# Expert stages walked in chunks of 128 rows laid end to end and written out, first chunks loaded ahead

## The chip, the cores and the metric

The kernel runs on one core of a Trainium2 chip. The metric is device time in microseconds (us) of one execution. Engines go by the names of the profile: PE is TensorE's matmul, PEld its weight load, DVE VectorE, ACT ScalarE, POOL GpSimd, SP SyncE, which here only issues DMAs and waits. Kernels are compared by the median of several runs; the profile is of one more execution, of which a hardware profiler recorded every instruction.

## The reference

Activations `x` of 4 blocks of 512 tokens with 128 channels pass through eight residual stages: four cross-attentions (L0 to L3), two mixtures of experts, one receptance-mixing stage and one deep six-layer transformer. The change touches only the two mixtures of experts, M0 (behind L0) and M2 (behind L2). Before each stage the tokens are layer-normalized. Cut to what matters, an expert stage is:

```python
scores = softmax(xt @ Wg.T)                      # all tokens, E experts
w, idx = top_k(scores, TOPK)
w = w / (w.sum(-1, keepdims=True) + 1e-20)
cw = zeros((T, E)).at[arange(T)[:, None], idx].add(w)
h = silu(einsum('td,ehd->teh', xt, W1)) * einsum('td,ehd->teh', xt, W3)
out = einsum('teh,edh->ted', h, W2)
y = einsum('te,ted->td', cw, out)
```

M0 has 8 experts of 352 hidden rows with the best 2 chosen, M2 has 64 experts of 96 rows with the best 8 chosen. All experts are computed for all tokens; the combine weights `cw` are zero for those that were not chosen. Everything is float32.

## The kernel before, in words

The activations lie in on-chip memory as 128 channels by 2048 tokens. Each of five engines has its own program; the stages follow one another in each (the program for SP begins at line 1364), and semaphores order the work between them. A stage starts when the semaphore `blk` says that all four blocks of the stage ahead are done.

**Routing.** An expert stage first goes over its four blocks in a loop of three and a last block written by itself: layer norm, gate matmul (L596), softmax and top-k on DVE, four transposes of the combine weights (L605), and a copy to `cwT` by ACT (L655). For each block SP waits for `cwT`, writes it to a DRAM tensor `cw_M0` or `cw_M2` (L800), waits for that DMA to finish and tells ACT that `cwT` is free again. L613 clears the four PSUM banks of the output with matmuls of zeros; ACT then loads the table for Silu (L662).

**The walk.** Then the experts are walked. A unit of work is one chunk of hidden rows on one block of 512 tokens: a gate matmul (L627), an up matmul (L629), Silu on ACT (L670), the product on DVE (L765), the product with the combine weights, broadcast over the rows, on POOL (L791), and a down matmul (L635) that adds into the block's bank. The down matmul of a unit stands two units behind its gate and up matmuls in PE's order. Since a float32 matmul is two passes, each of these lines shows two matmuls and two weight loads a unit.

In M0 an expert's 352 rows are the chunks 128, 128 and 96, so an expert is 4 blocks x 3 chunks = 12 units, and there are 8 x 12 = 96 units. Weights of two experts are held (`ring=2`), and the loop over experts takes two a turn: 4 turns of 24 units. In M2 the rows of all 64 experts already lie end to end: 64 x 96 / 128 = 48 chunks with 4 units each, 192 units, with weights of three chunks held and 16 turns of 12 units. In each turn the order written out for PE runs to `n + 2` steps, so that the down matmuls of a turn's last two units are issued before the next turn's first gate matmul:

```python
with pe.Fori(0, c["walk"] // R) as it:
    V0 = EB[m] + it * n
    for st in range(n + 2):
```

**SP's part.** After the last block's write, SP loads for each step of the walk the gate and up weights (L809), the down weights (L810) and the combine weights (L813): one row of the DRAM tensor, 2048 tokens, broadcast to all partitions of an expert's rows. In M0 that is one DMA of 1 MB, in M2 two DMAs, since 128 rows belong to two experts (`owners`). It waits on the down matmuls (`dn_mm`) so as not to overwrite weights in use, and PE and POOL wait for the step's DMAs on a semaphore of the buffer (`dring`). All of SP's DMAs here go on one queue, q1. Ahead of M0's part SP issues all weight loads of the attentions; ahead of M2's it waits for the stage M2 and issues the deep stage's first loads (`deep_load`).

Behind the walk, L638 ends the four sums with matmuls of zeros, and DVE adds the banks to `x` (L769). The deep stage at the end is a loop over layers whose body has PE's matmuls L1010, L1017, L1050 and others.

Of the kernel before, what the change touches and what calls it, by code (L numbers as in the profile page):

```python
# [18 lines left out]
ACT = mybir.ActivationFunctionType  # L19
ALU = mybir.AluOpType  # L20
# [3 lines left out]
D = 128  # L24
# [14 lines left out]
MOE = [dict(n="M0", e=8, k=2, h=352, walk=8, ch=[128, 128, 96], ring=2, eps=1e-20),  # L39
       dict(n="M2", e=64, k=8, h=96, walk=64 * 96 // 128, ch=[128], ring=3, eps=0.0)]  # L40
# [9 lines left out]
def program(nc, A, out, x_dram, cw_dram):  # L50
    ctx = ExitStack()
    with ctx:
# [36 lines left out]
        size = [2 * sum(c["ch"]) + len(c["ch"]) * D for c in MOE]  # L89
        wmoe = at_("wmoe")  # L90
        wgu, wdn = [], []
        for z, c in zip(size, MOE):
            up = 2 * sum(c["ch"])
            wgu.append([wmoe[:, r * z:r * z + up] for r in range(c["ring"])])
            wdn.append([wmoe[0:c["ch"][0], r * z + up:(r + 1) * z] for r in range(c["ring"])])
# [6 lines left out]
        cwb = [room[:, r * TOK:(r + 1) * TOK] for r in range(4)]  # L102
# [94 lines left out]
        dring = [[ctx.enter_context(nc.semaphore(f"ld_{c['n']}_{r}")) for r in range(c["ring"])] for c in MOE]  # L197
# [11 lines left out]
        EU = [NT * len(c["ch"]) for c in MOE]  # L209
        EB = [0, MOE[0]["walk"] * EU[0]]  # L210

        def owners(m, r):

            if m == 0:
                return [(r, 0, 128)]
            h, lo = MOE[m]["h"], r * 128
# [4 lines left out]
        round_ = [c["ring"] * sum(c["ch"]) // c["h"] for c in MOE]  # L221
        LOADED = [[16 * (2 + len(owners(m, r))) for r in range(c["ring"])] for m, c in enumerate(MOE)]

# [360 lines left out]
        def moe_pe(pe, m, stage):  # L585
            c = MOE[m]
            E, ch, R = c["e"], c["ch"], c["ring"]
# [28 lines left out]
            n = R * EU[m]  # L616
            H = sum(ch)
            with pe.Fori(0, c["walk"] // R) as it:
                V0 = EB[m] + it * n
                for st in range(n + 2):  # L620
                    if st < n:
                        r, (j, k) = st // EU[m], divmod(st % EU[m], len(ch))
                        if st % EU[m] == 0:
                            pe.wait_ge(dring[m][r], (it + 1) * LOADED[m][r])
                        o = sum(ch[:k])
# [952 lines left out]
```

## Time and profile before

| | us |
|---|---|
| three runs | 3442.15, 3455.46, 3458.17 |
| their median | 3455.46 |
| the profiled execution | 3444.89 |
| its span, first to last instruction | 3443.1 |
| PE busy in the span | 3086.1 (90%) |
| PEld, DVE, ACT, POOL busy | 1722.9, 2036.1, 1579.5, 1501.9 |
| mean granted TensorE clock | 0.944 of full speed |
| DMA | 154.70 MB in 57720 packets, mean 45 GB/s |

The span counts from the first instruction to the last. Busy times of different engines overlap. Shares over the whole span average eight different stages; the two expert stages lie at 180 to 500 us and 850 to 1440 us. A number in brackets behind a row of the timeline is how long the engine had been idle ahead of it, with what ended the wait; "issue" there is a wait for nothing but the engine's own sequencer. A row of the table by stretch has its start and end, its length, for PE, PEld, DVE, ACT and POOL the busy us with the count of instructions, then the granted TensorE clock as a share of full speed, the busy share of the DMA engines, and GB/s.

### The profile page before, as it was taken

Reading aid. Unit: us, or ns where it says so; the run is one execution under the profiler, and the core shown is the slowest. Engines: PE = TensorE matmul, PEld = TensorE weight load, DVE = VectorE, ACT = ScalarE, POOL = GpSimd, SP = SyncE. Lnnn points to the kernel's source line nnn. Section 1 sums busy time; section 2 is a strip of 40 time slices with the busy share of each in tenths; the row PEclk is TensorE's granted clock in tenths of the full one; section 3 lists DMA queues with packets and bytes.
Section 4 is the critical chain, followed back from the end, with each engine's and each line's share of the span. In section 5 each row is a group of like instructions: output and inputs, shape, how many; then the busy total and the mean of one; then the engine's idle time right before and its main releaser. Section 6 shows DMA issues by size and latency. Waiting matters only on the chain. (4 is left out here: it accounts for less than half of the span.)

```text
span 3443.1 us, 94265 instructions
## 1 busy us (share of the span) xinstructions
PE 3086.1 (90%) x35940; PEld 1722.9 (50%) x35940; DVE 2036.1 (59%) x3914; ACT 1579.5 (46%) x2852; POOL 1501.9 (44%) x1277
## 2 busy tenths in 40 slices
PE   6849989689499999896999999999999999999996
PEld 4524435255244444353555555555555555555554
DVE  5742225355322222256877787777777777777783
ACT  2512225256122222254656565665566566556563
POOL 4714432122144444335544554544454455454551
PEclk8869999699699999998999999999999999999998
DMA  2011100000344444201112112111211111111110
GB/s 70 1 38 38 56 19 1 0 0 1 85 128 110 123 117 118 56 1 38 33 28 51 46 27 52 34 40 28 51 40 33 37 48 39 29 45 46 33 27 32
DMA packets 57720, 154.70 MB, mean 45 GB/s; under 512 B 13281, under 2 KB 28290, under 8 KB 49634
## 3 DMA queue, kind: packets, MB, share of 16 engines
q1 hardware_dynamic: 57314, 149.01, 17.1%
q8 instruction: 289, 4.73, 0.6%
q14 instruction: 117, 0.96, 0.1%
HBM read 95.94 MB, written 2.69 MB: 29 GB/s over the span
## 5 line engine op out<-in xcount | busy, mean ns | idle before, releaser
L1289 POOL TENSOR_TENSOR arena<-arena 128x512 f32<-128x512 f32 x384 | 488.2, 1271 | 782.7 <-DVE arena L1232 782.7
L1177 ACT ACTIVATE arena<-ps 128x512 f32<-128x512 f32 x960 | 561.1, 595 | 310.6 <-PE ps L1017 145.3
L791 POOL TENSOR_TENSOR arena<-arena 128x512 f32<-128x512 f32 (+1 forms) x288 | 364.5, 1265 | 436.7 <-DVE arena L765 405.4
L765 DVE TENSOR_TENSOR arena<-ps,arena 128x512 f32<-128x512 f32 (+1 forms) x288 | 199.0, 691 | 581.7 <-PE ps L629 579.5
L1010 PE MATMUL ps<-arena 128*128 128x512 f32 x768 | 414.1, 621 | 58.7 <-DVE arena L1232 31.7
L670 ACT ACTIVATE arena<-ps 128x512 f32<-128x512 f32 (+1 forms) x288 | 171.8, 597 | 600.8 <-PE ps L627 600.8
L1293 POOL TENSOR_TENSOR arena<-arena,rs 128x512 f32<-128x512 f32 x384 | 400.9, 1044 | 69.5 <-DVE rs L1216 69.5
L1203 DVE TENSOR_REDUCE n<-arena 128x8 f32<-128x512 f32 x384 | 256.8, 669 | 193.3 <-ACT arena L1149 193.2
L1149 ACT ACTIVATE arena<-ps 128x512 f32<-128x512 f32 x384 | 228.8, 596 | 236.0 <-PE ps L1010 235.4
L627 PE MATMUL ps<-arena 128*128 128x512 f32 (+1 forms) x576 | 296.5, 596 | 20.0 <-DMA arena<-cw_M 20.0
L635 PE MATMUL ps<-arena 128*128 128x512 f32 (+1 forms) x576 | 293.0, 596 | 8.6 <-POOL arena L791 8.6
L629 PE MATMUL ps<-arena 128*128 128x512 f32 (+1 forms) x576 | 295.8, 595 | 0.0
L1017 PE MATMUL ps<-cst,arena 128*128 128x128 f32 x1536 | 246.7, 284 | 16.9 <-POOL arena L1293 16.7
L1232 DVE TENSOR_TENSOR arena<-ps,arena 128x512 f32<-128x512 f32 x384 | 261.3, 680 | 0.0
L1228 DVE TENSOR_TENSOR arena<-ps,arena 128x512 f32<-128x512 f32 x384 | 261.2, 680 | 0.0
L1017 PEld LDWEIGHTS ps<-cst,arena 128*128 128x128 f32 x1536 | 171.7, 142 | 164.1 <-issue 107.5
L1094 PEld LDWEIGHTS ps<-arena 128*128 128x128 f32 x1536 | 180.9, 193 | 78.5 <-issue 78.4
L1026 PE MATMUL ps<-arena 128*64 128x512 f32 x768 | 210.5, 627 | 5.2 <-ACT arena L1177 3.4
L574 POOL TENSOR_TENSOR arena<-arena,rc 128x616 f32<-128x616 f32 x96 | 116.9, 1217 | 206.1 <-DVE rc L539 206.0
L1094 PE MATMUL ps<-arena 128*128 128x128 f32 x1536 | 199.1, 283 | 1.5 <-ACT arena L1177 0.8
L232 POOL TENSOR_TENSOR rstd<-var,neghalf 128x4 f32<-128x4 f32 x56 | 58.3, 1040 | 322.7 <-DVE var L268 322.7
L1254 DVE TENSOR_TENSOR arena<-ps,lrc 128x1024 f32<-128x1024 f32 x96 | 117.6, 1225 | 128.9 <-PE ps L1073 128.1
(190 smaller groups left out, 4798.3 us busy)
## 6 DMA issues: line engine op xcount, KB each, us to landing
arena<-arena SPq DMA_DIRECT2D x384, 128.0 KB, 2.5
arena<-cw_M SPq DMA_DIRECT2D x32, 768.0 KB, 5.5
arena<-cw_M SPq DMA_DIRECT2D x32, 512.0 KB, 6.1
arena<-in_Wqkv SPq DMA_DIRECT2D x36, 256.0 KB, 2.9
arena<-cw_M SPq DMA_DIRECT2D x8, 1024.0 KB, 7.8
arena<-cw_M SPq DMA_DIRECT2D x32, 256.0 KB, 5.6
arena<-in_M2gu SPq DMA_DIRECT2D x48, 128.0 KB, 2.1
arena<-in_Wlo SPq DMA_DIRECT2D x6, 512.0 KB, 3.9
```

Of the source, the lines that this page charges most:

```text
L627: pe.matmul(ps[4 + st % 2][0:ch[k], :], wgu[m][r][:, o:o + ch[k]], xna[:, j * BT:(j + 1) * BT], start=True, stop=True).then_inc(s["gu_mm"], 1)
L629: pe.matmul(ps[6 + st % 2][0:ch[k], :], wgu[m][r][:, H + o:H + o + ch[k]], xna[:, j * BT:(j + 1) * BT], start=True, stop=True).then_inc(s[ ...
L635: pe.matmul(ps[j][:, :], wdn[m][r][0:ch[k], k * D:(k + 1) * D], hid[0:ch[k], v % 3, :], start=False, stop=False, skip_group_check=True).th ...
L791: pool.tensor_tensor(hid[0:ch[k], st % 3, :], gup[0:ch[k], st % 2, :], cwb[r][0:ch[k], j * BT:(j + 1) * BT], ALU.mult).then_inc(s["hid"], 1)
L1010: pe.matmul(ps[k % 2][:, :], xs[:, at:at + TT], wqkv[:, k * HALF:(k + 1) * HALF], start=True, stop=True).then_inc(s["qk_mm"], 1)
L1017: mm = pe.transpose(bank[:, c * TT:(c + 1) * TT], uu[:, 4 * (J % 2) + k, c * 128:(c + 1) * 128], ident)
L1094: mm = pe.matmul(ps[7][:, 0:TT], wlo[:, c * 128:(c + 1) * 128], oT[:, c, :], start=(c == 0), stop=(c == 7))
L1177: act.activation(dst, src, ACT.Copy).then_inc(s["ring_ev"], 1)
L1228: dve.tensor_tensor(heads(u), heads(ps[k % 2][:, :]), cos.to_broadcast([128, 8, LD]), ALU.mult)
L1232: dve.tensor_tensor(halves(w), halves(ps[k % 2][:, :])[:, :, ::-1, :], sin.rearrange("p l (a e) -> p l a e", a=2).to_broadcast([128, 8, 2, ...
L1289: pool.tensor_tensor(u, u, ww[:, k, :], ALU.add).then_inc(s["ad"], 1)
L1293: pool.tensor_tensor(heads(u), heads(u), rs[:, p, 8 * k:8 * k + 8].unsqueeze(2) .to_broadcast([128, 8, LD]), ALU.mult).then_inc(s["rope"], 1)
```

## The change

M0's rows are laid end to end as M2's were: 8 x 352 / 128 = 22 chunks of 128, most of one expert, some of two. Both stages hold three chunks (`WRING`). The loops over the walk are gone on all five engines: every unit is written out, with constants for what were loop variables. The weights of the first three chunks are loaded early: M0's behind the loads at the head of the kernel, M2's as soon as M0's sums are done. The combine weights of the first three chunks are broadcast block by block, each piece right after the block's write to DRAM; those of later chunks as before, in whole rows. The arrays on the host are arranged to fit. Cut to its core:

```diff
-MOE = [dict(n="M0", e=8, k=2, h=352, walk=8, ch=[128, 128, 96], ring=2, eps=1e-20),
-       dict(n="M2", e=64, k=8, h=96, walk=64 * 96 // 128, ch=[128], ring=3, eps=0.0)]
+MOE = [dict(n="M0", e=8, k=2, h=352, walk=8 * 352 // 128, eps=1e-20),
+       dict(n="M2", e=64, k=8, h=96, walk=64 * 96 // 128, eps=0.0)]
+WRING = 3
...
+        wmoe = at_("wmoe").rearrange("p (r n) -> p r n", r=WRING)
+        wgu, wdn = wmoe[:, :, 0:256], wmoe[:, :, 256:384]
...
+        EB = [0, MOE[0]["walk"] * NB]
+
+        def owners(m, c):
+
+            h, lo = MOE[m]["h"], c * 128
             return [(e, max(lo, e * h) - lo, min(lo + 128, e * h + h) - lo)
                     for e in range(lo // h, (lo + 127) // h + 1)]
...
+        def loaded(m, c):
+
+            return sum(16 * (2 + len(owners(m, a)) * (NB if a < WRING else 1)) for a in range(c % WRING, c + 1, WRING))
...
         def moe_pe(pe, m, stage):
...
-            n = R * EU[m]
-            H = sum(ch)
-            with pe.Fori(0, c["walk"] // R) as it:
-                V0 = EB[m] + it * n
-                for st in range(n + 2):
...
+            n = c["walk"] * NB
+            for st in range(n + 2):
+                if st < n:
+                    r, j = st // NB % WRING, st % NB
+                    if j == 0:
+                        pe.wait_ge(dring[m][r], loaded(m, st // NB))
+                    pe.wait_ge(s["up"], SLACK + EB[m] + st - 1)
+                    pe.matmul(ps[4 + st % 2][:, :], wgu[:, r, 0:128], xna[:, j * BT:(j + 1) * BT],
+                              start=True, stop=True).then_inc(s["gu_mm"], 1)
+                    pe.matmul(ps[6 + st % 2][:, :], wgu[:, r, 128:256], xna[:, j * BT:(j + 1) * BT],
+                              start=True, stop=True).then_inc(s["gu_mm"], 1)
+                v = st - 2
+                if v >= 0:
+                    r, j = v // NB % WRING, v % NB
+                    pe.wait_ge(s["hid"], SLACK + EB[m] + v + 1)
+                    pe.matmul(ps[j][:, :], wdn[:, r, :], hid[:, v % 3, :],
+                              start=False, stop=False, skip_group_check=True).then_inc(s["dn_mm"], 1)
...
         def moe_pool(pool, m, stage):
...
+            for st in range(MOE[m]["walk"] * NB):
+                r, j = st // NB % WRING, st % NB
+                if j == 0:
+                    pool.wait_ge(dring[m][r], loaded(m, st // NB))
+                pool.wait_ge(s["up"], SLACK + EB[m] + st + 1)
+                pool.wait_ge(s["dn_mm"], SLACK + EB[m] + st - 2)
+                pool.tensor_tensor(hid[:, st % 3, :], gup[:, st % 2, :], cwb[r][:, j * BT:(j + 1) * BT],
+                                   ALU.mult).then_inc(s["hid"], 1)
+
+        def moe_weights(sp, m, c):
+            names = [("M0gu", "M0dn"), ("M2gu", "M2dn")][m]
+            r = c % WRING
+            sp.dma_start(wgu[:, r, :], A[names[0]][:, bass.ts(c, 256)]).then_inc(dring[m][r], 16)
+            sp.dma_start(wdn[:, r, :], A[names[1]][:, bass.ts(c, D)]).then_inc(dring[m][r], 16)
 
         def moe_sp(sp, m, stage):
...
-            with sp.Fori(0, NB) as b:
+            for b in range(NB):
                 sp.wait_ge(s["cwT"], SLACK + m * NB + b + 1)
                 sp.dma_start(cw_dram[m][:, block_of(b)], cwT[0:E, :]).then_inc(d["cws"], 16)
                 sp.wait_ge(d["cws"], (m * NB + b) * 16 + 16)
                 sp.sem_inc(s["cws_out"], 1)
...
+                for c in range(WRING):
+                    for who, lo, hi in owners(m, c):
+                        row = cw_dram[m][who:who + 1, block_of(b)]
+                        sp.dma_start(cwb[c][lo:hi, block_of(b)], row.to_broadcast([hi - lo, BT]))\
+                          .then_inc(dring[m][c], 16)
+            for c in range(WRING, MOE[m]["walk"]):
+
+                sp.wait_ge(s["dn_mm"], SLACK + EB[m] + (c - WRING + 1) * NB)
+                moe_weights(sp, m, c)
+                for who, lo, hi in owners(m, c):
+                    row = cw_dram[m][who:who + 1, :]
+                    sp.dma_start(cwb[c % WRING][lo:hi, :], row.to_broadcast([hi - lo, TOK]))\
+                      .then_inc(dring[m][c % WRING], 16)
...
+            for c in range(WRING):
+                moe_weights(sp, 0, c)
             moe_sp(sp, 0, M0)
+            sp.wait_ge(s["moe"], SLACK + 1)
+            for c in range(WRING):
+                moe_weights(sp, 1, c)
             sp.wait_ge(s["blk"], SLACK + NB * M2)
             deep_load(sp)
             moe_sp(sp, 1, M2)
```

The programs for ACT and DVE change in the same way: the loop goes, and the operations on parts of 128 or 96 partitions become operations on all 128.

## Rows read from the trace of the kernel before

**Rows 1.** Busy us by stretch, M0's and M2's walk (columns are told above).

```profile
244.00:500.00 256.00, 251.77 (x581) 106.83 (x582) 68.75 (x100) 57.45 (x97) 121.40 (x96) 0.99 0.11 41
...
930.00:1440.00 510.00, 501.50 (x1156) 218.45 (x1156) 133.43 (x194) 114.64 (x192) 243.05 (x192) 1.00 0.46 115
```

**Rows 2.** Timeline of PE: start us, us, engine, line, operation; M0's boundary, then M2's.

```profile
371.16 1.02 PE L627 MATMUL ps<-arena 128*128 128x512 f32 x2
...
433.67 1.02 PE L627 MATMUL ps<-arena 128*128 128x512 f32 x2
...
970.22 1.02 PE L627 MATMUL ps<-arena 128*128 128x512 f32 x2
...
990.82 1.02 PE L627 MATMUL ps<-arena 128*128 128x512 f32 x2
...
1024.13 1.88 PE L635 MATMUL ps<-arena 128*128 128x512 f32 x4
1026.44 1.13 PE L635 MATMUL ps<-arena 128*128 128x512 f32 x2 [0.43 <-POOL arena L791]
1055.73 1.88 PE L635 MATMUL ps<-arena 128*128 128x512 f32 x4
```

**Rows 3.** Timeline of all engines, from M0's last routed block to its first matmul.

```profile
232.16 0.59 ACT L655 ACTIVATE arena<-ps 8x512 f32<-8x512 f32 x1 [5.51 <-PE ps L605]
...
234.92 0.41 SPq L809 DMA_DIRECT2D arena<-in_M0gu  x1
...
236.06 0.33 SPq L813 DMA_DIRECT2D arena<-cw_M  x1
...
243.98 2.07 PE L627 MATMUL ps<-arena 128*128 128x512 f32 x2 [10.15 <-DMA arena<-cw_M]
```

**Rows 4.** Timeline of all engines, from a routed block of M2 to its first matmuls.

```profile
911.32 0.59 ACT L655 ACTIVATE arena<-ps 64x512 f32<-64x512 f32 x1 [3.11 <-PE ps L605]
...
920.00 0.47 SPq L800 DMA_DIRECT2D cw_M<-arena  x1
922.80 0.36 SPq L809 DMA_DIRECT2D arena<-in_M2gu  x1
923.35 0.35 SPq L810 DMA_DIRECT2D arena<-in_M2dn  x1
...
930.81 2.07 PE L627 MATMUL ps<-arena 128*128 128x512 f32 x2 [9.88 <-DMA arena<-cw_M]
...
937.75 1.02 PE L635 MATMUL ps<-arena 128*128 128x512 f32 x2
```

**Rows 5.** PE's waits from 940 to 1438 us: total, times, longest; the whole answer.

```profile
PE ps L635 <- POOL arena L791: 6.9, 16, 0.4
```

**Rows 6.** Landing times by line: L813 in M2's walk and at M0's start, L810 throughout.

```profile
L813 SPq DMA_DIRECT2D arena<-cw_M x90: 332/352/644, 947.8 to 1408.5; - x90
DMA to landing us min/median/max: 2.9/5.5/6.7
...
L813 SPq DMA_DIRECT2D arena<-cw_M x2: 333/333/333, 236.1 to 237.7; - x2
DMA to landing us min/median/max: 7.8/8.9/10.0
...
L810 SPq DMA_DIRECT2D arena<-in_M2dn x48: 333/351/352, 923.3 to 1407.5; - x48
DMA to landing us min/median/max: 1.8/1.9/8.9
```

**Rows 7.** DMA queues (packets, MB, share of 16 engines): 960 to 1440, 1700 to 2000 us.

```profile
q8 instruction: 1, 0.02, 0.0%
...
q8 instruction: 43, 0.70, 1.0%
```

**Rows 8.** Busy us by stretch, in the deep stage (columns as in rows 1).

```profile
1700.00:2000.00 300.00, 287.02 (x5271) 175.81 (x5270) 235.54 (x427) 182.56 (x339) 150.15 (x133) 1.00 0.17 40
```

**Rows 9.** Timeline of PE at the layer loop's branch in the deep stage.

```profile
2074.34 2.05 PE L1010 MATMUL ps<-arena 128*128 128x512 f32 x2 [4.70 <-issue]
```

More of the change, by code:

```diff
@@ L87, in program @@
         wgate = [sb(c["n"] + "gate", [D, c["e"]]) for c in MOE]
[L89 to L95, printed above, removed]
+        wmoe = at_("wmoe").rearrange("p (r n) -> p r n", r=WRING)
+        wgu, wdn = wmoe[:, :, 0:256], wmoe[:, :, 256:384]
         room = at_("room")
@@ L101, in program @@
         ots0 = room[:, 6144:8192].rearrange("p (b n) -> p b n", b=NB)
-        cwb = [room[:, r * TOK:(r + 1) * TOK] for r in range(4)]
+        cwb = [room[:, r * TOK:(r + 1) * TOK] for r in range(WRING)]
         rw = {w: sb("rw" + w, [D, D]) for w in ("r", "k", "v")}
@@ L196, in program @@
               "out", "ve0", "ve1", "ve2", "ve3", "save")}
-        dring = [[ctx.enter_context(nc.semaphore(f"ld_{c['n']}_{r}")) for r in range(c["ring"])] for c in MOE]
+        dring = [[ctx.enter_context(nc.semaphore(f"ld_{c['n']}_{r}")) for r in range(WRING)] for c in MOE]
         X0, M0, X1, RW, X2, M2, X3, Y = range(8)
@@ L586, in moe_pe @@
             c = MOE[m]
-            E, ch, R = c["e"], c["ch"], c["ring"]
+            E = c["e"]
             pe.wait_ge(s["blk"], SLACK + NB * stage)
@@ L802, in moe_sp @@
                 sp.sem_inc(s["cws_out"], 1)
-            names = [("M0gu", "M0dn"), ("M2gu", "M2dn")][m]
-            with sp.Fori(0, c["walk"] // R) as it:
-                for r in range(R):
-                    e = it * R + r
-                    sp.wait_ge(s["dn_mm"], SLACK + EB[m] + (e - R + 1) * EU[m])
-                    sp.dma_start(wgu[m][r], A[names[0]][:, bass.ts(e, 2 * H)]).then_inc(dring[m][r], 16)
-                    sp.dma_start(wdn[m][r], A[names[1]][:, bass.ts(e, nch * D)]).then_inc(dring[m][r], 16)
-                    for who, lo, hi in owners(m, r):
-                        row = cw_dram[m][bass.ds(it * round_[m] + who, 1), :]
-                        sp.dma_start(cwb[r][lo:hi, :], row.to_broadcast([hi - lo, TOK])).then_inc(dring[m][r], 16)
+                for c in range(WRING):
[10 more added lines that the diff above has]
+                      .then_inc(dring[m][c % WRING], 16)
         def rwkv_pe(pe, stage):
@@ L1538, in layout @@
     a["M0gate"], a["M2gate"] = g["L0_ffn_Wg"].T, g["L2_ffn_gate"].T
-    a["M0gu"] = np.concatenate([g["L0_ffn_W1"], g["L0_ffn_W3"]], 1).transpose(2, 0, 1).reshape(D, -1)
-    a["M0dn"] = padded(g["L0_ffn_W2"].transpose(0, 2, 1), 128)
     gate, up = np.split(g["L2_ffn_gate_up_proj"], 2, 1)
-    walk = MOE[1]["walk"]
-    a["M2gu"] = np.concatenate([gate.reshape(walk, 128, D), up.reshape(walk, 128, D)], 1).transpose(2, 0, 1)\
-        .reshape(D, -1)
-    a["M2dn"] = g["L2_ffn_down_proj"].transpose(0, 2, 1).reshape(walk, 128, D).transpose(1, 0, 2).reshape(128, -1)
+    for c, one, two, down in zip(MOE, (g["L0_ffn_W1"], gate), (g["L0_ffn_W3"], up),
+                                 (g["L0_ffn_W2"], g["L2_ffn_down_proj"])):
+        n, walk = c["n"], c["walk"]
+        a[n + "gu"] = np.concatenate([one.reshape(walk, 128, D), two.reshape(walk, 128, D)], 1)\
+            .transpose(2, 0, 1).reshape(D, -1)
+        a[n + "dn"] = down.transpose(0, 2, 1).reshape(walk, 128, D).transpose(1, 0, 2).reshape(128, -1)
     for w in "rkv":
```

76 lines of the change are left out of this document (14 added, 62 removed).

## The prediction

> **What bounds the kernel now.** I read the table by stretch first. In the walks over the experts, 244 to 500 us (M0) and 930 to 1440 (M2), TensorE is busy 251.8 of 256 us and 501.5 of 510, at a granted clock of 0.99 and 1.00; no other engine passes half of that [rows 1]. So a walk is as long as its matmuls, and only fewer matmuls or fewer gaps of TensorE shorten it.
>
> Then TensorE's own timeline, to price a unit and a gap. A unit (gate, up and down matmul of one chunk and one block) repeats: in M2, first matmul to first matmul, 8 units take 990.82 - 970.22 = 20.60 us, so **2.575 us a unit** [rows 2]. At the end of each loop iteration the gate and up matmuls run out and TensorE waits 0.43 us for POOL's product; the M2 period is 1055.73 - 1024.13 = 31.60 us for 12 units, the M0 period 433.67 - 371.16 = 62.51 us for 24. That leaves 31.60 - 12 x 2.575 = 0.70 and 62.51 - 24 x 2.575 = 0.71: **0.70 us a boundary** [rows 2].
>
> Then the start of each walk. The first matmul waits 10.15 us in M0 and 9.88 in M2, both for the broadcast of combine weights from DRAM [rows 3, 4]. The list of waits shows TensorE waiting for no DMA between 940 and 1438 us, only for POOL at the 16 drains [rows 5].
>
> **The change part by part.**
>
> *M0 in full chunks.* 8 experts of 352 rows are 2816 rows, which is 22 chunks of 128 where 24 (128, 128, 96) were walked. A 96-row chunk costs TensorE as much as a full one: the equation for M0's period, a third of it such chunks, gives the same unit. So 2 chunks x 4 blocks = 8 units go: 8 x 2.575 = **20.6 us**. TensorE sets the end here, so all of it counts.
>
> *Written out.* M0 had 4 iterations and M2 16, each ending in a drain; afterwards each stage has one. 18 x 0.70 = **12.6 us**. Lower bound: only the visible idle goes, 18 x 0.43 = 7.7. No larger end: nothing else is in the period. The other engines lose their loops too, but none of them sets the pace [rows 1].
>
> *First chunks' combine weights by block.* Before, SP finished the last block's write to DRAM, then issued weights (from 234.92) and the 1 MB broadcast (236.06), and TensorE started at 243.98 [rows 3]; that broadcast took 7.8 us to land [rows 6], so 0.12 us lies behind the landing. Afterwards three blocks' pieces have gone during routing, the weights are long in, and at 234.92 SP issues the last block's 256 KB piece. The nearest rows for its landing are the broadcasts of the steady M2 walk, at least 2.9, median 5.5, at most 6.7 us with up to 1 MB in the queue [rows 6]; the 64 KB weight loads land in 1.8 us at best [rows 6]. I take 2.9, as nothing stands ahead of this piece. M0 starts at 234.92 + 2.9 + 0.12 = 237.94, a gain of 6.0. In M2 chunk 0 has two owners, so the second piece counts, one issue of 0.55 us later (923.35): 926.37 instead of 930.81, a gain of 4.4 [rows 4]. Together **10.4 us**; with landings of 1.8 it is 12.6, with 6.7 it is 2.8. Below that: the pieces of block 3 of 4 in M2 are issued from about 914.7 (block ready at 911.9, write 2.8), six at 0.55 us, until 918.0, ahead of the next write at 920.00 [rows 4]; were they still landing 6.7 us later (924.7), that write would be 1.9 us late against 922.80. So the lower end is 2.8 - 1.9 = 0.9.
>
> A rule speaks against the cut into pieces. The Trainium skill, "SBUF — State Buffer", section "The DMA setup-cost knee", says that each transfer pays some 2 us whatever its size, and advises the largest single transfer. By its fit I estimate 2.6 us for 256 KB, so the starts would gain 11.0 instead of 10.4; the trace's 1.8 us for 64 KB agrees with the fixed part. What the rule objects to, more transfers, falls mostly on pieces whose landing nobody waits for.
>
> *What moves, and what it passes.* Six weight loads go to the head of the kernel, behind all others on SP, which next waits for M0's first routed block, a stage later; six more go behind the end of M0, where SP would wait until M2. At 0.55 us an issue that is 3.3 us of SP each, covered by the attention stages in between, cost 0; without that cover each would add the 3.3 us and a landing of about 2. The new wait on SP (end of M0) has only those loads and M2's loads behind it. The 4 (M0) or 6 (M2) pieces a block take SP 2.2 or 3.3 us; in M2 they end at 918.0, as worked out above, 2 us ahead of the next block's write, so they hold up no block; M0's are fewer.
>
> *M0's steady loads.* A chunk now needs its weights and 1 MB of combine weights every 4 units, 10.3 us, instead of every 12, 30.9. A chunk is asked for when its buffer's old one is done, 6 units or 15.5 us ahead of use. Landing took 7.8 to 10.0 us at M0's start, with the queue full [rows 6], and four issues take 2.2, so it is covered, as in M2, which runs this very scheme without a DMA wait [rows 5]. Cost 0; if landings passed 13 us, each would show behind TensorE.
>
> *Longer code.* The loop bodies stayed on chip: one packet on the instruction queue q8 in 480 us of M2. Code that runs once is fetched: 1700 to 2000 us shows 43 such packets [rows 7] for 10,541 matmuls and weight loads [rows 8], 245 each. M0 and M2 afterwards have 280 units of 12, so 3360 or about 14 packets. In 1700 to 2000 us TensorE is still busy 287 of 300 us [rows 8], so I take 0; the other end is the first rival.
>
> Here the skill has a rule to set beside the boundary. The rows: 0.70 us, which the drain explains, and one packet in all those turns. The Trainium skill, "Runtime: NRT & Kernel Launch", section "Instruction fetch mechanics", says that a taken branch to a page outside the two that are held stalls for a fetch, and that straight code streams mostly hidden. At the layer loop's branch the trace agrees, with a gap of 4.70 us [rows 9]; at the expert loops it shows none. The sum by it is the last rival.
>
> *The clock.* The first pair of each walk takes 2.07 us against 1.02 later [rows 2 to 4], half the rate, so the lower level of 1.2 GHz; in M2 this costs at most 937.75 - 930.81 - 6 x 2.575 / 3 = 1.8 us until the first down matmul [rows 4], and I take as much for M0. A shorter wait ahead might spare it: 0 to 3.6. I take 0, since the waits of the routing ahead of it stay.
>
> **Sum:** 20.6 + 12.6 + 10.4 = 43.6 us. The profiled execution took 3444.89 us (span 3443.1 and 1.8 around it) and would take 3401.3. The three runs give 3442.15, 3455.46 and 3458.17, so it stands 10.6 under their median. I subtract from the mean of all four, 3450.2: **3406.6 us**, 1.3% faster. About 0.5%, 17 us, is what a measurement can tell from no change.
>
> **The rivals.**
> - *The straight code stalls on its own fetching (slower).* Place: TensorE in the walks, packets queued among broadcasts that keep the DMA engines 46% busy [rows 1]. Price: at the layer loop's branch TensorE waits 4.70 us for nothing but its own sequencer [rows 9]. For: 1700 to 2000 us, where code streams unharmed, has these engines only 17% busy [rows 8]. Against: at 245 instructions a packet is wanted every 53 us of a walk, far above any landing time here. With 13 packets exposed 61 us are lost: 3468 us. It turns the sign from 10 exposed packets on.
> - *The start isn't earlier.* Something besides the broadcast is late: 10.4 us lost, 3417 us. For: a piece's landing is only bounded. Against: TensorE's waits name the broadcast [rows 3, 4].
> - *Every loop branch also costs a fetch.* Then 18 boundaries at 4.70 us instead of 0.70 would be worth 85 us instead of 12.6: 3334 us. Against: the periods themselves, and one packet in 480 us [rows 2, 7]. This is what the Trainium skill's runtime rule would give if these loops left their pages.
>
> **How the numbers follow.** Forecast 0.85, no earlier start 0.06, fetch stalls 0.07, branch fetches 0.02. The forecast's bounds are gains from 20.6 + 7.7 + 0.9 = 29.2 to 20.6 + 12.6 + 12.6 + 3.6 = 49.4; taken from the slowest and fastest run, 3429 and 3393. With the second rival inside it, the range of 3391 to 3430 holds 0.9 by these cases; the bounds themselves come from few rows, so I make it no narrower. Faster by over 0.5%: 0.85 + 0.06 + 0.02 = 0.93. The fetch case divides by how many packets show: 0.03 within 0.5%, 0.04 slower.
>
> **What would show it.** Right: 280 gate matmuls instead of 288 at an unchanged 0.858 us, a third of a unit; one wait for POOL in a walk instead of 4 and 16; first matmuls 4 (M0) and 5 us (M2) behind TensorE's last work of the routing; walks of about 88 x 2.575 + 1.8 + 0.70 = 229 us (M0) and 497 (M2) from the first gate to the last down matmul. Wrong: waits of TensorE for DMA or its sequencer in the middle of a walk, units longer than 2.575 us, or a first matmul still 10 us late. If the walks shrink as said and the total doesn't, the time came back behind them.

## The result and the profile after

Measured side by side, the kernel before took 3445.11 us (median of five runs, 3442.15 to 3458.17) and the changed one 3392.50 (median of five, 3385.63 to 3403.99). The ratio is 0.984, with an interval of 0.9814 to 0.9866: 1.6% faster. The prediction was 3406.6; the gain of 52.6 us is 9.0 more than the 43.6 forecast, and the base was taken 5.1 too high.

The profiled execution of the changed kernel took 3403.99 us (span 3402.2), the slowest of its five. First the walks, by stretch (columns as in [rows 1]):

```profile
250.00:480.00 230.00, 229.18 (x532) 100.86 (x531) 60.81 (x88) 52.54 (x88) 111.33 (x88) 0.99 0.34 104
907.00:1405.00 498.00, 497.54 (x1156) 219.60 (x1155) 132.86 (x192) 114.68 (x192) 242.92 (x192) 1.00 0.46 114
```

TensorE is still what a walk is made of, now 99.6% and 99.9% of it. The timeline of the changed kernel, both walks from the first cleared bank to the last down matmul (gate is L614 now, down L622, the pieces L783, the write to DRAM L777; it answers to [rows 2 to 4]):

```profile
243.21 1.91 PE L604 MATMUL ps<-zerob 128*128 128x512 bf16 x4
...
244.07 0.27 SPq L777 DMA_DIRECT2D cw_M<-arena  x1
...
245.59 1.75 SPq L783 DMA_DIRECT2D arena<-cw_M  x4
...
249.70 2.05 PE L614 MATMUL ps<-arena 128*128 128x512 f32 x2 [4.58 <-DMA arena<-cw_M]
...
253.05 1.02 PE L614 MATMUL ps<-arena 128*128 128x512 f32 x2
...
256.49 1.02 PE L622 MATMUL ps<-arena 128*128 128x512 f32 x2
...
475.36 1.88 PE L622 MATMUL ps<-arena 128*128 128x512 f32 x4
478.06 1.12 PE L622 MATMUL ps<-arena 128*128 128x512 f32 x2 [0.82 <-POOL arena L764]
...
899.85 1.91 PE L604 MATMUL ps<-zerob 128*128 128x512 bf16 x4
...
900.71 0.47 SPq L777 DMA_DIRECT2D cw_M<-arena  x1
903.04 3.00 SPq L783 DMA_DIRECT2D arena<-cw_M  x6
...
906.60 2.04 PE L614 MATMUL ps<-arena 128*128 128x512 f32 x2 [4.84 <-DMA arena<-cw_M]
...
1403.34 1.13 PE L622 MATMUL ps<-arena 128*128 128x512 f32 x2 [0.46 <-POOL arena L764]
```

From the first unit's down matmul to that of unit 86 are 475.36 - 256.49 = 218.87 us for 85 units: 2.575 each, unchanged. A walk ends once, with one wait for POOL. From the cleared banks to the first gate matmul are 249.70 - 243.21 = 6.49 and 906.60 - 899.85 = 6.75 us; before they were 12.06 and 11.80.

TensorE's waits within the walks, 256 to 480 and 915 to 1405 us: each line is the whole answer (total, times, longest).

```profile
PE ps L622 <- POOL arena L764: 0.8, 1, 0.8
...
PE ps L622 <- POOL arena L764: 0.5, 1, 0.5
```

No DMA and no "issue" is among them. The DMA queues from 907 to 1405 us (packets, MB, share):

```profile
q1 hardware_dynamic: 20374, 56.39, 45.4%
q8 instruction: 9, 0.15, 0.1%
```

The q8 packets of the trace hold 16,384 bytes each, and M2's 192 units are 192 x 12 = 2304 matmuls and weight loads of TensorE, some 256 to a packet. So TensorE's written-out code was fetched in 9 packets, and it waited for none.

To see where the rest came from I cut every profile at four events: TensorE's first clearing of the banks of M0 and of M2 (start of L604, L613 before), and the first sum of each stage on DVE (L747, L769 before). "Head" is all ahead of M0's clearing, "mid" lies between the two expert stages, "deep" runs from M2's first sum to the end. Eight profiles hold a record of only three of the four clearing matmuls (before_again, after_third, late_weights, the three shifts, both early_gate). There the cut is the start of the line's second weight load, with which the first matmul starts where both are recorded. The last column adds the four taken branches of TensorE's layer loop (a mean of a run's four is a quarter of it).

| profile | span | head | M0 | mid | M2 | deep | 4 branches |
|---|---|---|---|---|---|---|---|
| before | 3443.1 | 231.9 | 265.3 | 421.8 | 520.3 | 2003.8 | 18.8 |
| before_again | 3453.4 | 243.4 | 265.7 | 421.6 | 520.1 | 2002.4 | 18.0 |
| after | 3402.2 | 243.2 | 236.9 | 419.8 | 505.5 | 1996.8 | 15.4 |
| after_again | 3387.9 | 229.0 | 236.8 | 419.9 | 505.3 | 1996.9 | 13.9 |
| after_third | 3388.1 | 229.0 | 236.8 | 419.9 | 505.5 | 1996.9 | 14.8 |
| pad24 | 3405.2 | 228.3 | 257.0 | 420.5 | 505.2 | 1994.3 | 17.1 |
| drains | 3416.4 | 243.6 | 239.3 | 420.8 | 516.3 | 1996.4 | 14.1 |
| whole_rows | 3392.8 | 230.6 | 239.0 | 421.0 | 508.7 | 1993.4 | 14.5 |
| late_weights | 3393.4 | 230.4 | 237.0 | 423.1 | 505.9 | 1997.0 | 14.6 |
| before_shift110 | 3453.4 | 243.4 | 265.1 | 423.2 | 521.4 | 2000.4 | 13.9 |
| shift146 | 3396.1 | 230.9 | 236.8 | 420.0 | 505.3 | 2003.2 | 18.2 |
| shift64 | 3404.5 | 231.8 | 237.0 | 419.8 | 505.3 | 2010.6 | 16.6 |
| early_gate | 3380.2 | 231.8 | 231.1 | 423.0 | 499.0 | 1995.3 | 14.2 |
| early_gate_again | 3373.1 | 228.0 | 231.4 | 423.0 | 499.0 | 1991.7 | 15.0 |

Between before and after, M0 gave 28.4 and M2 14.8, so the walks gave 43.2 of the 43.6 forecast. Beside that the deep stage, which the change doesn't touch, became 7.0 shorter and mid 2.0, and the head of this one execution is 11.3 longer: 43.2 + 7.0 + 2.0 - 11.3 = 40.9, which is 3443.1 - 3402.2. Two things wanted an explanation: the deep stage's 7 us, and the head.

### The profile page after: what moved, and what is told of

It reads as the page before. It is cut to its first block, busy times and chain, and to the rows that moved or that the text cites. A ratio compares the mean times of both kernels' runs of the same rounds, so it can differ in the third digit from the quotient of the medians.

```text
span 3402.2 us, 92031 instructions
## 1 busy us (share of the span) xinstructions
PE 3070.7 (90%) x35892; PEld 1724.1 (51%) x35892; DVE 2030.8 (60%) x3906; ACT 1575.1 (46%) x2844; POOL 1491.1 (44%) x1269
## 4 chain that ended last, share of the span: by engine, by line
PE 28%; DVE 11%; issue 6%; ACT 3%; DVEq 1%; DMA 1%; POOL 0%; SPq 0%; POOLq 0%; ACTq 0%
PE ps L989 6%; PE ps L1005 4%; PE ps L1052 3%; PE ps L1029 3%; DVE lmx L1216 2%; DVE arena L1211 2%; PE ps L1073 2%; DVE lsm L1226 2%; PE ps L1063 2%; PE ps L1103 2%; PE ps L996 2%; PE ps L1091 2%; DVE arena L1207 1%; PE ps L1095 1%; ACT arena L1156 1%
## 5 line engine op out<-in xcount | busy, mean ns | idle before, releaser
L1268 POOL TENSOR_TENSOR arena<-arena 128x512 f32<-128x512 f32 x384 | 488.1, 1271 | 779.1 <-DVE arena L1211 779.1
L1156 ACT ACTIVATE arena<-ps 128x512 f32<-128x512 f32 x960 | 561.1, 595 | 311.1 <-PE ps L996 144.7
L764 POOL TENSOR_TENSOR arena<-arena 128x512 f32<-128x512 f32 x280 | 354.3, 1265 | 403.8 <-PE ps L622 271.7
L743 DVE TENSOR_TENSOR arena<-ps,arena 128x512 f32<-128x512 f32 x280 | 193.7, 692 | 543.8 <-PE ps L616 543.8
L989 PE MATMUL ps<-arena 128*128 128x512 f32 x768 | 410.2, 616 | 53.3 <-DVE arena L1211 46.4
L653 ACT ACTIVATE arena<-ps 128x512 f32<-128x512 f32 x280 | 167.2, 597 | 561.7 <-PE ps L614 561.7
L1128 ACT ACTIVATE arena<-ps 128x512 f32<-128x512 f32 x384 | 228.8, 596 | 233.9 <-PE ps L989 233.3
L614 PE MATMUL ps<-arena 128*128 128x512 f32 x560 | 288.8, 597 | 9.4 <-DMA arena<-cw_M 9.4
L616 PE MATMUL ps<-arena 128*128 128x512 f32 x560 | 287.5, 595 | 0.0
L622 PE MATMUL ps<-arena 128*128 128x512 f32 x560 | 285.8, 592 | 1.3 <-POOL arena L764 1.3
L1211 DVE TENSOR_TENSOR arena<-ps,arena 128x512 f32<-128x512 f32 x384 | 261.1, 680 | 0.0
L1207 DVE TENSOR_TENSOR arena<-ps,arena 128x512 f32<-128x512 f32 x384 | 261.1, 680 | 0.0
```

Source lines behind the costliest of these rows:

```text
L614: pe.matmul(ps[4 + st % 2][:, :], wgu[:, r, 0:128], xna[:, j * BT:(j + 1) * BT], start=True, stop=True).then_inc(s["gu_mm"], 1)
L616: pe.matmul(ps[6 + st % 2][:, :], wgu[:, r, 128:256], xna[:, j * BT:(j + 1) * BT], start=True, stop=True).then_inc(s["gu_mm"], 1)
L764: pool.tensor_tensor(hid[:, st % 3, :], gup[:, st % 2, :], cwb[r][:, j * BT:(j + 1) * BT], ALU.mult).then_inc(s["hid"], 1)
L989: pe.matmul(ps[k % 2][:, :], xs[:, at:at + TT], wqkv[:, k * HALF:(k + 1) * HALF], start=True, stop=True).then_inc(s["qk_mm"], 1)
L1156: act.activation(dst, src, ACT.Copy).then_inc(s["ring_ev"], 1)
L1207: dve.tensor_tensor(heads(u), heads(ps[k % 2][:, :]), cos.to_broadcast([128, 8, LD]), ALU.mult)
```

## The experiments

**Theories.** For the walks: the three terms of the sum, each by itself (full chunks, drains, starts); against it, that another term is larger and makes up for one that is smaller. For the deep stage: TensorE's instructions arrive in packets of 16 KB (the q8 packets above), the program ahead of the layer loop became longer, and so the loop stands elsewhere within a packet; against it, that the stage's work or loads shifted, that the granted clock differs, or that it is scatter. For the head: that the six early weight loads delay it; against it, that it differs from execution to execution in either kernel.

**The change once more, and with one term undone each.** The first four ran on one chip with the kernel before at 3441.88 (median of ten). after_again is the changed kernel as it is.

> The changed kernel once more, unedited. Theory (the two walks account for 43 us in every execution, the attention stage L0 ahead of them varies by itself with TensorE's clock, and the deep stage is some 7 us shorter for a reason of its own): walk M0 from its first cleared bank to its first sum 236.9 us and M2 507.4, both within 1 us; the deep stage (last sum of M2's to the end of the span) again about 1995 us against 2002; M0's first cleared bank anywhere from 232 to 243 us; ratio to before 0.983 to 0.987. Rival (the deep stage's 7 us is scatter too): the deep stage anywhere from 1995 to 2002. Rival (the early weight loads lengthen L0): the first cleared bank at 243 again.

3388.07 us, ratio 0.9842 (0.9825 to 0.9859). Its head is 229.0 with the same early weight loads, so these don't make the long head. Deep is 1996.9 again. M2's 505.3 is what it was in after; the 507.4 expected for it missed.

pad24 pads M0's experts with zero rows to three full chunks, so that the walk has 24 chunks again:

```diff
-MOE = [dict(n="M0", e=8, k=2, h=352, walk=8 * 352 // 128, eps=1e-20),
+MOE = [dict(n="M0", e=8, k=2, h=384, walk=8 * 384 // 128, eps=1e-20),
...
+        more = ((0, 0), (0, c["h"] - one.shape[1]), (0, 0))
+        one, two = np.pad(one, more), np.pad(two, more)
```

> The first part undone: each expert of M0 is padded with zero rows from 352 to 384, so that M0 walks 24 chunks (96 units) again, all else as changed. Theory (a unit costs 2.575 us of TensorE, 8 units 20.6): M0's walk 20.6 us longer than in the changed kernel, 257.5 from first cleared bank to first sum, M2's unchanged; total 20 us above the changed kernel, ratio to before about 0.990. Rival (a chunk of 96 real rows was cheaper, or the saved units were hidden): under 15 us longer.

M0 became 257.0 - 236.8 = 20.2 us longer, against 20.6 for 8 units. The page has the gate line at its old count:

```profile
L614 PE MATMUL ps<-arena 128*128 128x512 f32 x576 | 297.0, 597 | 8.7 <-DMA arena<-cw_M 8.7
```

Same 597 ns a matmul: the term of the full chunks is right. The timed runs went from 3407.03 (the profiled one, with a short head) to 3428.68 with a median of 3422.93, ratio 0.9939 (0.9918 to 0.9961). That is 34.9 above after_again, where 20 was expected. A long head would make up the other 15 us, but no profile of such a run was taken, and that stays open.

drains keeps the code written out but gives TensorE's order the old turns:

```diff
-            for st in range(n + 2):
-                if st < n:
+            turn = 24 if m == 0 else 12
+            for g, st in [(g, st) for g in range(0, n, turn) for st in range(g, min(g + turn, n) + 2)]:
+                if st < min(g + turn, n):
...
-                if v >= 0:
+                if v >= g:
```

> The drains put back without the loops: PE's order again lets the last two down matmuls of every 24 units of M0 and every 12 of M2 go ahead of the next gate matmul, 3 and 15 times; everything stays written out. Theory (a boundary costs 0.70 us and all of it is the drain): M0's walk 2.1 and M2's 10.5 us longer than in the changed kernel, total 12.6 us above it, ratio about 0.988. Rival (part of a boundary was the loop's branch): less than 9 us in all; if the branch was all of it, 0.

TensorE's waits in M2's walk (930 to 1420 us) are those of [rows 5] again, without any loop:

```profile
PE ps L623 <- POOL arena L765: 7.4, 16, 0.5
```

M0 grew by 2.5 and M2 by 11.0, together 13.5 against the 12.6 forecast for the boundaries. The cost of a boundary is thus the drain, 13.5 / 18 = 0.75 us here, and not the loop's branch, and the rival of the branch fetches in the walks (3334 us) is refuted. 3417.36 us, ratio 0.9911 (0.9883 to 0.9939); its profile has the long head, 243.6.

whole_rows loads the first chunks' combine weights in whole rows, after the last block's write:

```diff
+            for c in range(WRING):
+                for who, lo, hi in owners(m, c):
+                    row = cw_dram[m][who:who + 1, :]
+                    sp.dma_start(cwb[c][lo:hi, :], row.to_broadcast([hi - lo, TOK])).then_inc(dring[m][c], 16)
```

> The pieces undone: the first three chunks' combine weights go as whole rows of 2048 tokens behind the last block's write, as before, with the weights still loaded early. Theory (the start waits for the landing of 1 MB behind one write, 5.5 to 6.7 us without weights ahead of it, against some 3.5 for a piece): first gate matmul 2 to 4 us later in each walk than in the changed kernel, so a wait of 6.6 to 8.6 us in M0 and 6.8 to 8.8 in M2; total 4 to 8 us more. Rival (the weights' early loading gave the whole gain): the wait stays at 4.6 and 4.8.

The two starts in its timeline:

```profile
237.98 2.05 PE L614 MATMUL ps<-arena 128*128 128x512 f32 x2 [5.45 <-DMA arena<-cw_M]
...
900.49 2.05 PE L614 MATMUL ps<-arena 128*128 128x512 f32 x2 [7.94 <-DMA arena<-cw_M]
```

M0 lost 2.2 us, M2 3.4 against after_again. The first gate matmul itself came 1.1 and 3.5 us later behind the cleared banks; in M0 that is less than the theory's 2. Timed: 3399.48 us, ratio 0.9888 (0.9865 to 0.9911).

late_weights leaves the pieces but issues the first chunks' weights only with the last block's pieces:

```diff
-            for c in range(WRING):
-                moe_weights(sp, 0, c)
...
-            sp.wait_ge(s["moe"], SLACK + 1)
-            for c in range(WRING):
-                moe_weights(sp, 1, c)
...
                 for c in range(WRING):
+                    if b == NB - 1:
+                        moe_weights(sp, m, c)
                     for who, lo, hi in owners(m, c):
```

> Only the early loading undone: the first three chunks' weights are issued behind the last block's write, each chunk's two loads ahead of its pieces. Theory (two issues of 0.55 us and 192 KB go ahead of the piece): TensorE's wait 1.1 to 2 us longer at each start than in the changed kernel, 5.5 to 6.5 us in M0 and M2, total 2 to 4 us more. Rival (the early weights carry most of the gain at the start): waits of 8 us or more.

```profile
237.13 2.05 PE L614 MATMUL ps<-arena 128*128 128x512 f32 x2 [4.83 <-DMA arena<-cw_M]
...
898.06 2.05 PE L614 MATMUL ps<-arena 128*128 128x512 f32 x2 [5.65 <-DMA arena<-cw_M]
```

The waits grew by 0.4 and 0.8 us, less than the theory's least, and M0 and M2 by 0.2 and 0.4 over after_third of the same call. So with the pieces kept, the early weights are worth almost nothing in the walks (mid is 3.2 us longer, of which more below), and with the early weights kept, the pieces are worth 2.2 + 3.4 = 5.6 of the 10.6 that the starts gained. Undone singly, the two don't add up to the whole; it would fit that each alone already relieves the queue, but a run with both undone and all else kept was not made. Its timed ratio, 0.9863 (0.9842 to 0.9885) beside after_third's 0.984 (0.982 to 0.986), is no clear difference.

```diff
         def _(pe):
+            for _ in range(292):
+                pe.wait_ge(s["total"], SLACK)
```

before_again is the kernel before for a second profile; before_shift110 puts 220 waits (7,040 bytes) into it, so its loop stands where the changed kernel's does; shift146 puts 292 (9,344) into the changed kernel, which makes 12 whole packets, so its loop stands where the old one's did.

> The kernel before once more, unedited, for a second profile of it. Theory (the deep stage is longer in the kernel before than in every written-out version, by the layer loop's branch on TensorE and what hangs on it): deep stage 2002 to 2005 us, the branch 4.4 to 4.9 us four times, loop period 304 to 305; the first cleared bank of M0 either near 230 or near 243 us. Rival (the first profile's deep stage was a long draw): the deep stage at 1994 to 1998.

> The kernel before with 220 waits, 110 instructions, put at the head of TensorE's program, where it idles for the first loads anyway, so that the layer loop lies at the same place within a 16 KB instruction packet as in the changed kernel. Theory (how long the layer loop's branch waits for its fetch depends on that place): the branch 3.3 to 3.9 us, deep stage about 1997, total 4 to 7 us below the kernel before, ratio 0.998. Rival (the place does not matter; the written-out stages change the deep stage in another way): the branch stays at 4.4 to 4.9 and the deep stage at 2002 to 2005.

> The changed kernel with 292 waits, 146 instructions, at the head of TensorE's program, so that the layer loop lies at the same place within a 16 KB packet as in the kernel before (its program grew by 187264 bytes; with these it is 196608, twelve packets). Theory (place): the branch back at 4.4 to 4.9 us, deep stage 2001 to 2005, total 4 to 7 us above the changed kernel. Rival (place does not matter): the branch at 3.3 to 3.9 and the deep stage at 1994 to 1998.

The layer loop's line in four profiles, as TensorE's sequencer (PEldq) has it: times, then min/median/max in ns and first and last start; the least of the five is the last one, not taken. Before:

```profile
L981 PEldq COMPARE_BRANCH  x5: 76/4588/4902, 2069.1 to 3287.1; - x5
```

before_shift110:

```profile
L981 PEldq COMPARE_BRANCH  x5: 83/3367/3780, 2083.1 to 3299.3; - x5
```

After:

```profile
L960 PEldq COMPARE_BRANCH  x5: 83/3770/3946, 2034.0 to 3248.7; - x5
```

shift146:

```profile
L960 PEldq COMPARE_BRANCH  x5: 83/4498/4772, 2021.6 to 3239.1; - x5
```

The branch goes with the place, not with the kernel: 4.2 to 4.9 us a turn at the old place, 3.4 to 3.9 at the new one. Deep goes back to 2003.2 in shift146; in before_shift110 it falls to 2000.4, by 2 to 3.4 us only, about half of what the theory asked. The walks in shift146 are those of after_third. Timed, before_shift110 took 3438.97 us, ratio 0.9979 (0.9956 to 1.0001), and shift146 3397.79, ratio 0.985 (0.9815 to 0.9884), both against 3443.86 for the kernel before. Neither interval tells the shift from no shift: the evidence is in the profiles, one each. (before_again took 3455.17 us and shift64 3406.73, timed once each.)

The branches' sums differ by 2.6 to 4.9 us between the old place and the new one in the unshifted profiles. A further part shows in the last layer, behind the loop. TensorE's timeline there, before:

```profile
3398.38 1.89 PE L1073 MATMUL ps<-arena 64*32 64x64 f32 x125 [0.34 <-ACT arena L1177]
3401.74 0.42 PE L1073 MATMUL ps<-arena 64*32 64x64 f32 x3 [1.47 <-issue]
```

and shift146 (its lines are numbered otherwise):

```profile
3350.12 1.83 PE L1052 MATMUL ps<-arena 64*32 64x64 f32 x113 [0.34 <-ACT arena L1156]
3353.71 0.47 PE L1052 MATMUL ps<-arena 64*32 64x64 f32 x15 [1.75 <-issue]
```

One burst of 128 small matmuls stops before its end for nothing but the sequencer, 1.47 us here, 2.17 in before_again, 1.75 in shift146. The eleven other profiles, none of them with TensorE's code at the old place, have no such stop there. In the trace of before a packet of 16 KB comes in on q8 from 3399.50 to 3400.43, and the matmuls go on 1.3 us behind it; in shift146 it is 3351.28 to 3352.42, and 1.3 us again. That fits a wait for code but doesn't prove it: at the new place a packet comes in too, 1.8 us behind the burst's start (after, after_again) instead of 1.1 to 1.2.

Branches and this stop together cover all but 2.1 us of the difference of before and after, all but 0.5 of that of before and after_again; that rest isn't located. Some profiles don't fit the account: before_shift110 has the branches of after_again and no stop, yet 3.5 us more; pad24, with its loop at another place again, has branches of 17.1 us in a stage of 1994.3; whole_rows, with TensorE's program as in after, is 3.4 us shorter than after; and the two profiles of early_gate lie 3.6 apart. So a single profile of this stage is good to some 4 us.

Two rivals for the rest were not tested. The shifts move TensorE's program alone, while the change moved those of the other engines too. And the granted clock differs: by the trace's clock records TensorE had the lower level (1.2 GHz) for 106 to 108 us of the stage in before, before_again and before_shift110, and for 81 to 101 in all others; after and after_again, equally long, differ by 13 us in it. So the place of the code moves this stage by several microseconds, as shift146 shows: the three profiles at the old place take 2002.4 to 2003.8 us, and the ten others, shift64 aside, 1991.7 to 2000.4. But the branch and the stop aren't all that moves with it or beside it.

shift64 puts 128 waits (4,096 bytes) into the changed kernel, a third place.

> The changed kernel with 128 waits, 64 instructions, at the head of TensorE's program: a third place of the layer loop within a packet. Theory (the branch's wait follows the place): four branches alike within 0.5 us, at another length than 3.3 to 3.9 or at the one of these; the walks unchanged at 236 to 237 and 505. No number is forecast for the branch; 3.9 to 4.4 us if it grows evenly from the one place to the other.

That missed: not alike within half a microsecond, and 13.7 us longer in deep. TensorE's timeline at the first two branches, then the weight loads at the first:

```profile
2028.71 1.86 PE L989 MATMUL ps<-arena 128*128 128x512 f32 x2 [6.11 <-issue]
...
2336.96 1.87 PE L989 MATMUL ps<-arena 128*128 128x512 f32 x2 [7.71 <-issue]
```

```profile
2025.95 0.19 PEld L989 LDWEIGHTS ps<-arena 128*128 128x128 f32 x1 [3.59 <-issue]
2028.72 0.29 PEld L989 LDWEIGHTS ps<-arena 128*128 128x128 f32 x1 [2.58 <-issue]
```

Here TensorE stops twice for its sequencer: once for the branch, 3.54 us, and again 2.58 us between the first and the second weight load of the loop's first matmul. In all four turns the first matmul waits 27.5 us, the longest 7.7; in after it waits some 3.6 a turn. In the first turn a q8 packet comes in from 2026.27 to 2027.21, inside the second stop; in after one comes in at the same point, 0.3 us behind the loop's first matmul (2038.49), and nothing stops for it. That fits a loop that begins at the very end of a packet, so that the next is needed at once.

**A version that starts earlier.** TensorE's first gate matmuls need only the weights; the combine weights are POOL's affair. early_gate gives the first three chunks' weights a semaphore of their own:

```diff
-                    if j == 0:
-                        pe.wait_ge(dring[m][r], loaded(m, st // NB))
+                    if st == 0:
+                        pe.wait_ge(d[f"w{m}"], 16 * 2 * WRING)
+                    elif j == 0 and st // NB >= WRING:
+                        pe.wait_ge(dring[m][r], loaded(m, st // NB))
...
+            sem = d[f"w{m}"] if c < WRING else dring[m][r]
```

> A further step: TensorE's first gate matmul of each walk waits for the first three chunks' weights alone, under a semaphore of their own, and no longer for their combine weights, which only POOL needs. Theory (the 4.3 to 4.8 us that TensorE still waits at each start are then filled with the gate and up matmuls of three units): no wait of TensorE for a DMA at either start, each walk 3 to 4.5 us shorter, total 6 to 9 us below the changed kernel, ratio to before about 0.982. Rival (POOL's first product still sets the pace, and the wait only moves behind the third unit): each walk less than 1.5 us shorter.

> The early gate once more, on the same chip as the changed kernel. Theory (both walks together are 13 us shorter, in every execution): walks 230.7 and 498.2 us within 1 us, median 8 to 14 us below the changed kernel's of the same call. Rival (the time comes back in the stages between, whose sum was 423.8 us against 419.8 to 421.0): those stages again at 423 or more and the median less than 8 us below.

> The changed kernel, beside the early gate on one chip. Expected: ratio to before 0.983 to 0.986, walks 236.9 and 505.4 us, deep stage 1996 to 1997.

early_gate: 3384.17 us, ratio 0.9824 (0.9795 to 0.9853). In the third call, with after_third beside it: 3382.26 against 3389.44, ratios 0.9819 (0.98 to 0.9837) and 0.984 (0.982 to 0.986), so 7.2 us by the medians, with intervals that overlap, where 8 to 14 was expected of the second. In the profiles M0 and M2 are 231.2 and 499.0, that is 5.6 and 6.4 under the mean of the three profiles of the change: more than the 3 to 4.5 expected of a walk. The timeline of TensorE in early_gate, at M0's start (gate L616, up L618, down L624):

```profile
232.25 1.49 PE L604 MATMUL ps<-zerob 128*128 128x512 bf16 x3 [0.22 <-issue]
233.53 1.49 PE L616 MATMUL ps<-arena 128*128 128x512 f32 x2
234.86 1.02 PE L618 MATMUL ps<-arena 128*128 128x512 f32 x2
...
239.22 1.12 PE L624 MATMUL ps<-arena 128*128 128x512 f32 x2
```

The wait is gone, and the second pair already takes 1.02 us; in after the first two take 2.05 and 1.68, and the first fast one is at 253.05. From the cleared banks to the first gate matmul M0 gained 6.3 - 1.7 = 4.6 us and M2 6.6 - 1.7 = 4.9 (means of the three profiles of the change, and early_gate); the remaining 1.0 and 1.5 us lie behind the first gate matmul, where the slow pairs are. Part of it comes back in mid, as the rival had it (423.0 against 419.8 to 421.0 in the versions of the change that keep the old wait, late_weights apart).

Mid goes with the granted clock in every profile. By the clock records TensorE had the lower level for 138 to 139 us of it where mid is 419.8 to 420.5, for 142 where it is 420.8 to 421.8 (before among them), and for 145 to 146 where it is 423.0 to 423.2 (early_gate, late_weights, before_shift110). Seven us more at half the rate are 3.5 us of matmuls, about what mid is longer; this is an estimate from those records. What sets the level apart between the versions no run tells.

**The two heads.** The transposes of the cross-attention L0 (L380, before L389) between 60 and 100 us, by shape: count, busy us, mean ns. Before and before_again:

```profile
L389 PE MATMUL ps<-cst,arena 128*77 128x128 f32 x85 | 14.4, 323 | 0.0
```

```profile
L389 PE MATMUL ps<-cst,arena 128*77 128x128 f32 x62 | 15.5, 431 | 0.0
```

After and after_again:

```profile
L380 PE MATMUL ps<-cst,arena 128*77 128x128 f32 x61 | 15.3, 431 | 0.0
```

```profile
L380 PE MATMUL ps<-cst,arena 128*77 128x128 f32 x88 | 12.8, 289 | 0.0
```

All four profiles with a head of 243 to 244 us (before_again, before_shift110, after, drains) have the matmuls at 429 to 431 ns throughout this stretch; the ten with 228 to 232 are at 280 for much of it. The clock records say the same: in the four they begin only at 102.7 to 103.1 us, with the full level, and there the transposes fall to 281 ns (103 to 123 us of before_again); in the ten TensorE has the full level by 74.1 us at the latest. So the head is 11 to 16 us longer when TensorE stays at the slow rate in L0 until about 103 us, in either kernel. What decides it from one execution to the next isn't settled.

## Why the prediction came out as it did

*Full chunks, 20.6.* Right, mechanism and size: 280 units instead of 288 at the same 2.575 us; undone, 20.2.

*Boundaries, 12.6.* Right: 18 drains gone, units unchanged; put back, 13.5, which is 0.9 above what was called the largest end. The lower bound of 7.7, the visible idle alone, was too low: the periods [rows 2] gave the price.

*Starts, 10.4.* Right in sum (5.6 in M0 and 5.1 in M2, 10.6), in part by luck, as two errors cancelled. In M0 the first matmul stood 249.70 - 245.59 = 4.1 us behind the issue of the last block's first piece, where 3.0 was taken; SP was half a microsecond quicker instead, 1.5 us from the write's issue to the piece's (244.07 to 245.59) against 2.0 to the weights' before (232.91 to 234.92). In M2 the matmul stood 906.60 - 903.04 = 3.6 us behind the first piece's issue, just what was taken for two pieces, and SP was again half a microsecond quicker. The landing times of all pieces in after:

```profile
L783 SPq DMA_DIRECT2D arena<-cw_M x40: 303/428/597, 213.8 to 905.6; - x40
...
DMA to landing us min/median/max: 2.6/3.9/5.8
```

The 2.9 taken was nearer to the best case than to the median.

By the Trainium skill, "SBUF — State Buffer", section "The DMA setup-cost knee", the estimate was 2.6 for a piece; the trace has that at best, and the cut into pieces, against which the section speaks, paid here nonetheless.

*Covers.* The moved weight loads, the pieces' issues and M0's steady loads cost nothing that shows: no wait for DMA inside a walk, and the write of M2's last block is not late.

*The clock.* Taken at 0, and right: at both starts the first pair still takes 2.05 and 2.04 us, at a granted clock of 0.50 (249.7 to 251.5 and 906.6 to 908.4 us), the lower level. Of the 3.6 us kept as a possible gain early_gate shows 2.5, but only because TensorE doesn't wait there.

*Longer code: the step that failed.* The prediction asked only whether the new code stalls where it stands, took 0, and made a stall the slower rival. It doesn't stall: 9 packets in M2's walk and no wait of TensorE for its sequencer, so that rival is refuted. But longer code also moves the code behind it. The layer loop's branch [rows 9] was read as a fixed price of 4.70 us; it is 3.3 to 3.9 at the new place, a small stop in the last layer goes, and the deep stage is 7 us shorter. So the sum lacked a term: taken as 0, it was a gain of 7, of which branches and stop show 5 to 6, and shift146 gives 6.3 back. With it the measured gain, 52.6, is above the 49.4 that all terms at their best would give; what else is in the 7 stays open. By the Trainium skill, "Runtime: NRT & Kernel Launch", section "Instruction fetch mechanics", a taken branch out of the two pages held waits for its page to be fetched; at the layer loop every trace agrees, with 3.3 to 5.0 us a branch. The same section has the crossing of a 16 KB boundary in straight code mostly hidden; in the walks the trace agrees, and in the last layer's burst at the old place there is a stop of 1.47 to 2.17 us that would fit a crossing that isn't hidden.

*The base: a second miss.* I subtracted from 3450.2, the mean of four executions. Executions of this kernel fall in two groups by the head; by their times two of the four had the long one, and the five of the measurement have their median among the short, 3445.11. That is 5.1 of the 14.1 us by which the forecast was too high. By the profiles of before and after the other 9.0 are 7.0 in the deep stage and 2.0 in mid (419.8 against 421.8, with 138.4 us at the lower clock against 141.8), and 0 from the walks within half a microsecond. That it comes out to the tenth is chance, as medians and profiles are of different executions. With like heads the profiles agree: before and after_again differ by 55.2 in span, before_again and after by 51.2.

The rival of a start that isn't earlier fell with the first gate matmuls, 5.6 and 5.1 us nearer to the cleared banks.

## What to carry to other kernels

Where one engine fills a stage, count its instructions and its drains from the periods in the timeline: the two such terms came out within a microsecond each. Whenever code is lengthened, ask what it moves: price a loop's branch behind the edit as a range (TensorE stood still for 3.1 to 7.7 us a turn here), and tell it from the edit by shifting the old kernel by the same number of bytes. Before subtracting from a base, see whether its runs fall in groups, and take profiles of the same group.

## What the runs showed of the hardware

TensorE's stop at one and the same taken branch, with what is fetched behind it, ran from 3.1 us (drains) to 7.7 (shift64) with the place of the loop; 4,096 bytes of waits that do nothing made the deep stage about 14 us longer (shift64), 9,344 about 6 (shift146).

A granted clock of 1.00 can stand for a missing record. From 40 to 60 us the row of before says 0.50, the lower of the two levels (1.2 GHz), and its transposes take 432 ns; before_again says 1.00, and they take 431. But the clock records of before_again begin at 103.0 us; ahead of that there is none. Before, by stretch and by shape:

```profile
40.00:60.00 20.00, 17.59 (x55) 9.12 (x54) 13.32 (x30) 6.08 (x10) 13.88 (x10) 0.50 0.00 0
```

```profile
L389 PE MATMUL ps<-cst,arena 128*77 128x128 f32 x18 | 4.7, 432 | 0.0
```

before_again:

```profile
40.00:60.00 20.00, 18.17 (x54) 9.43 (x54) 13.67 (x29) 6.08 (x10) 14.45 (x10) 1.00 0.00 0
```

```profile
L389 PE MATMUL ps<-cst,arena 128*77 128x128 f32 x16 | 4.0, 431 | 0.0
```

So the time of a known form is the surer sign. And a wait at the start of a walk costs twice: without it (early_gate) the second pair of matmuls took 1.02 us, while behind a wait of 4.58 us two pairs ran slow (2.05 and 1.68), the first of them at a granted clock of 0.50.
